# A decoder's cross-attention phase: value matmuls in two blocks of six slots instead of four of three, one masked copy instead of two

### What does this kernel compute?

```python
qh = (q @ Wq + bq).reshape(B, LQ, HEADS, D_K).transpose(0, 2, 1, 3)
kh = (k @ Wk + bk).reshape(B, LKV, HEADS, D_K).transpose(0, 2, 1, 3)
vh = (v @ Wv + bv).reshape(B, LKV, HEADS, D_K).transpose(0, 2, 1, 3)
scale = 1.0 / np.sqrt(D_K)
scores = jnp.einsum('bhqd,bhkd->bhqk', qh, kh) * scale
attn = jax.nn.softmax(scores, axis=-1)
out = jnp.einsum('bhqk,bhkd->bhqd', attn, vh)
concat = out.transpose(0, 2, 1, 3).reshape(B, LQ, D_MODEL)
return concat @ Wo + bo
```

### What does the change do?

The value matmuls stand in two blocks of six slots, after the scores of slot 7 (slots 0 to 5) and of the next batch's slot 1 (slots 6 to 11), and the ring `PT` has eight buffers instead of six. `aT` is evicted in slot 1 instead of 2, in an order that puts the two halves of each pair side by side; `aT` and `zb` lie in one tile, so that one masked copy of 128x448 in slot 4 merges both, in place of two of 128x224 in slots 3 and 4. The mask `upper` is twice as large. The groups of heads are ordered otherwise (still five of two and six of one): the maxima in slots 2 and 3 are now single. TensorE does 48 semaphore increments before its first instruction of the phase.

```diff
--- before.py
+++ after.py
@@ -66,9 +66,9 @@
     row = np.arange(128)
     batch_of = np.where(row % 32 < FB * LR, row % 32 // LR, -1)
     own_batch = (batch_of[:, None] == np.arange(FT)[None, :] // S).astype(f)
-    upper = np.repeat((row[:, None] % 32 >= DK).astype(np.int32), 2 * S, axis=1)
+    upper = np.repeat((row[:, None] % 32 >= DK).astype(np.int32), 4 * S, axis=1)
     own_rows = np.repeat((row[:, None] % LR == np.arange(LR)[None, :]).astype(f)[:, :, None], E // LR, axis=2)
-    return {"c_upper": upper.reshape(128, 2, S), "c_own_batch": own_batch, "c_own_rows": own_rows, "c_vmask": vmask, "c_ident": ident, "c_masks": np.ascontiguousarray(masks), "c_keep": keep.reshape(128, SEG * S)}
+    return {"c_upper": upper, "c_own_batch": own_batch, "c_own_rows": own_rows, "c_vmask": vmask, "c_ident": ident, "c_masks": np.ascontiguousarray(masks), "c_keep": keep.reshape(128, SEG * S)}
 
 
 def after(eng, sem, value):
@@ -791,6 +791,7 @@
 VW = DK + 1
 LOADS = 2 * len(RUNS)
 PAIRS = B // 2
+LEAD = 48
 SCE = SC + 1
 
 
@@ -806,25 +807,25 @@
     wkp, wvp = ([m.att[f"{n}{i}"] for i in range(2)] for n in ("wkp", "wvp"))
     ctxp = [[m.att[f"ctxp{j}{i}"] for i in range(2)] for j in range(2)]
     wo = sb("wo", [128, UNITS // 2, E])
-    upper = sb("upper", [128, 2, S], I32)
+    upper = sb("upper", [128, W], I32)
     idb = sb("idb", [128, 128], BF16)
     KS = [[sb(f"KS{k}{j}", [SHIFT_ROW + 1, NH, SC], BF16) if k or j else m.att["KS00"] for j in range(2)] for k in range(2)]
     QS = [[sb(f"QS{k}{j}", [SHIFT_ROW + 1, NH, S], BF16) if k or j else m.att["QS00"] for j in range(2)] for k in range(2)]
     V = [m.att["V0"], sb("V1", [128, 2, CHUNKS, NH * VW + 1])]
-    RING = 6
-    HEADS = [(0, 2), (2, 1), (3, 2), (5, 1), (6, 2), (8, 1), (9, 2), (11, 1), (12, 2), (14, 1), (15, 1)]
+    RING = 8
+    BLOCK = SLOTS // 2
+    HEADS = [(0, 2), (2, 1), (3, 2), (5, 1), (6, 2), (8, 1), (9, 1), (10, 1), (11, 2), (13, 1), (14, 2)]
     GROUPS_OF = len(HEADS)
     MAXIMA = {**{8 + g: (2, (g,)) for g in range(4)}, **{g - 4: (1, (g,)) for g in range(4, GROUPS_OF)}}
     PT = [sb(f"PT{k}", [128, W]) for k in range(RING)]
     nm = sb("nm", [S, NH], BF16)
     ones = sb("ones", [NH, SC], BF16)
     mT = sb("mT", [NH, S], BF16)
-    aT = sb("aT", [128, W])
-    zb = [sb(f"zb{i}", [128, 2, S]) for i in range(2)]
-    lz = sb("lz", [128, 2, S])
-    rz = sb("rz", [128, 2, S])
+    both = sb("both", [128, 2, 2, 2 * S])
+    aT, zb = (both[:, :, i, :] for i in range(2))
+    lz = sb("lz", [128, 2 * S])
+    rz = sb("rz", [128, 2 * S])
     aN = sb("aN", [128, 2, S])
-    by_unit = aT[:, :].rearrange("p (w r s) -> p w r s", w=2, r=2)
     r2 = sb("r2", [S, E])
     x2 = [sb(f"x2{k}", [S, E]) for k in range(2)]
     st = sb("st_a", [S, 6])
@@ -870,13 +871,13 @@
 
     def bank_of(g, i):
 
-        return 2 if g % 2 and g < GROUPS_OF - 1 else i
+        return 2 if g % 2 else i
 
     with nc.Block() as block:
         @block.sync
         def _(sp):
             sp.dma_start(wo[:, :, :], io["Wo_units"]).then_inc(s["w_here"], 16)
-            sp.dma_start(upper[:, :, :], io["c_upper"]).then_inc(s["w_here"], 16)
+            sp.dma_start(upper[:, :], io["c_upper"]).then_inc(s["w_here"], 16)
             sp.wait_ge(s["ones_done"], 2)
             sp.dma_start(KS[0][0][SHIFT_ROW:SHIFT_ROW + 1, :, :], ones[:, :]).then_inc(s["ones_in"], 16)
             sp.dma_start(KS[0][1][SHIFT_ROW:SHIFT_ROW + 1, :, :], ones[:, :]).then_inc(s["ones_in"], 16)
@@ -945,6 +946,8 @@
         @block.tensor
         def _(pe):
             pe.wait_ge(s["w_here"], NW)
+            for _ in range(LEAD):
+                apart(pe, m)
 
             def project(kind, q, i, jq, prior):
                 after(pe, *prior)
@@ -1024,11 +1027,11 @@
                             mm.then_inc(s["st_ps"], 1)
                         row_scores(0)
                         if slot == 1 and there(b - 1, B):
-                            for c in range(CHUNKS):
-                                weigh(b - 1, k if j else nk, 1 - j, SLOTS - CHUNKS + c)
-                        elif slot % CHUNKS == 1 and slot > 1 and there(b, B):
-                            for c in range(CHUNKS):
-                                weigh(b, k, j, slot - 1 - CHUNKS + c)
+                            for n in range(BLOCK):
+                                weigh(b - 1, k if j else nk, 1 - j, BLOCK + n)
+                        if slot == 1 + BLOCK and there(b, B):
+                            for n in range(BLOCK):
+                                weigh(b, k, j, n)
                         if there(b + 1, B) and slot == 7:
 
                             pe.wait_ge(s["max_done"], (b + 2) * GROUPS_OF)
@@ -1087,17 +1090,16 @@
                             after(dve, s["lz_done"], b - 1)
                             apart(dve, m)
                             for r in range(2):
-                                dve.stream_shuffle(zb[r][:, :, :], by_unit[:, :, r, :], [DK - r] * 32).then_inc(s["zb_done"], 1)
-                            dve.wait_ge(s["zb_done"], b * 4 - 2)
+                                dve.stream_shuffle(zb[:, r, :], aT[:, r, :], [DK - r] * 32).then_inc(s["zb_done"], 1)
+                        if there(b - 1, B) and slot == 4:
+                            dve.wait_ge(s["zb_done"], b * 3 - 1)
                             apart(dve, m)
-                            dve.copy_predicated(zb[0][:, :, :], upper[:, :, :], zb[1][:, :, :]).then_inc(s["zb_done"], 1)
-                        if there(b - 1, B) and slot == 4:
-                            dve.copy_predicated(by_unit[:, :, 0, :], upper[:, :, :], by_unit[:, :, 1, :]).then_inc(s["zb_done"], 1)
+                            dve.copy_predicated(both[:, 0, :, :].rearrange("p k n -> p (k n)"), upper[:, :], both[:, 1, :, :].rearrange("p k n -> p (k n)")).then_inc(s["zb_done"], 1)
                         if there(b - 1, B) and slot == 6:
                             dve.wait_ge(s["rz_done"], b)
                             after(dve, s["wo_ps"], b - 1)
-                            dve.wait_ge(s["zb_done"], b * 4)
-                            dve.tensor_tensor(aN[:, :, :], by_unit[:, :, 0, :], rz[:, :, :], ALU.mult).then_inc(s["aN_done"], 1)
+                            dve.wait_ge(s["zb_done"], b * 3)
+                            dve.tensor_tensor(aN[:, :, :].rearrange("p w s -> p (w s)"), aT[:, 0, :], rz[:, :], ALU.mult).then_inc(s["aN_done"], 1)
                         a, _, _, groups = maxima(b, j, slot, k)
                         if there(a, B):
 
@@ -1143,18 +1145,18 @@
                             after(act, s["pv_ps"], n + 1 - RING)
                             act.activation(PT[(j * SLOTS + slot) % RING][:, :], st_bank[slot % 2][:, 0:W], ACT.Exp).then_inc(s["pt_done"], 1)
                         if there(b - 1, B):
-                            if slot == 2:
+                            if slot == 1:
                                 act.wait_ge(s["pv_ps"], b * SLOTS)
                                 after(act, s["aN_done"], b - 1)
-                                act.activation(aT[:, :], pv_bank[:, 0:W], ACT.Copy).then_inc(s["aT_done"], 1)
+                                act.activation(aT.rearrange("p r (w s) -> p r w s", w=2), pv_bank[:, 0:W].rearrange("p (w r s) -> p r w s", w=2, r=2), ACT.Copy).then_inc(s["aT_done"], 1)
                             if slot == 4:
 
-                                act.wait_ge(s["zb_done"], b * 4 - 1)
-                                act.activation(lz[:, :, :], zb[0][:, :, :], ACT.Ln).then_inc(s["lz_done"], 1)
+                                act.wait_ge(s["zb_done"], b * 3)
+                                act.activation(lz[:, :], zb[:, 0, :], ACT.Ln).then_inc(s["lz_done"], 1)
                             if slot == 5:
                                 act.wait_ge(s["lz_done"], b)
                                 after(act, s["aN_done"], b - 1)
-                                act.activation(rz[:, :, :], lz[:, :, :], ACT.Exp, scale=-1.0).then_inc(s["rz_done"], 1)
+                                act.activation(rz[:, :], lz[:, :], ACT.Exp, scale=-1.0).then_inc(s["rz_done"], 1)
                             if slot == 10:
                                 act.wait_ge(s["mv_done"], b)
                                 act.activation(lnv[:, :], mv[:, 1:2], ACT.Ln, bias=m.eps[0:S, :]).then_inc(s["lnv_done"], 1)
```

### Where does the old version spend its time?

How to read it: one execution, slowest core, us unless ns; L and a number is a source line. 1 busy time by engine, 2 the same in 40 slices (tenths; PEclk the granted TensorE clock), 3 DMA queues, 4 the chain that set the end, 5 groups by cost and what they waited for, 6 DMA issues and landing times. The chain is left out here.

```text
span 1072.0 us, 28061 instructions
## 1 busy us (share of the span) xinstructions
PE 909.8 (85%) x9208; PEld 749.0 (70%) x9208; DVE 830.3 (77%) x1654; ACT 572.6 (53%) x1188; POOL 582.3 (54%) x665
## 2 busy tenths in 40 slices
PE   3588888878855699999999999999983899999996
PEld 2477777778754467777777777777652688888886
DVE  3588888888754868888888888888853978888885
ACT  0565656566422267777777777777762223333332
POOL 4668776776648645555555555556301643433333
PEclk9799999999986799999999999999996899999999
DMA  4101101010014676676767776677701100000001
GB/s 133 35 10 36 34 17 34 17 34 9 17 44 114 176 183 169 171 174 176 182 176 182 177 173 171 177 181 183 171 8 58 45 5 23 21 21 21 21 19 35
DMA packets 84276, 97.39 MB, mean 91 GB/s; under 512 B 33090, under 2 KB 77316, under 8 KB 81028
## 3 DMA queue, kind: packets, MB, share of 16 engines
q1 hardware_dynamic: 84212, 96.58, 35.2%
HBM read 68.52 MB, written 27.87 MB: 90 GB/s over the span
## 5 line engine op out<-in xcount | busy, mean ns | idle before, releaser
L1110 DVE TENSOR_REDUCE nm<-bank 112x1 bf16<-112x375 f32 (+1 forms) x352 | 244.7, 720 | 59.5 <-PE bank L1009 59.2
L1144 ACT ACTIVATE PT<-bank 128x448 f32<-128x448 f32 x384 | 206.0, 548 | 90.5 <-PE bank L1022 89.4
L1009 PE MATMUL bank<-KS,QS 126*112 126x375 bf16 x512 | 148.9, 343 | 21.4 <-DVE nm L1110 14.3
L1022 PE MATMUL bank<-QS,KS 127*128 127x112 bf16 x1536 | 140.6, 214 | 2.6 <-ACT PT L1144 2.6
L1540 POOL TENSOR_TENSOR hT<-h,hT 128x448 fp32r<-128x448 f32 x64 | 79.2, 1272 | 103.7 <-DVE hT L124 103.7
L1022 PEld LDWEIGHTS bank<-QS,KS 127*128 127x128 bf16 x1536 | 98.4, 99 | 37.9 <-ACT PT L1144 12.1
L124 POOL CAST kp<-kf 128x375 bf16<-128x375 f32 x64 | 31.8, 497 | 141.3 <-ACT kf L1179 126.3
L131 PEld LDWEIGHTS bank<-w,hT 128*112 128x112 f32 x768 | 92.0, 175 | 12.1 <-issue 6.0
L987 PE MATMUL bank<-PT,V 128*17 128x112 f32 (+1 forms) x3072 | 100.1, 263 | 0.3 <-ACT aT L1149 0.2
L131 PE MATMUL bank<-w,hT 128*112 128x256 f32 x768 | 96.6, 281 | 3.1 <-POOL hT L1540 2.8
L131 PE MATMUL bank<-xp,w 128*128 128x448 f32 x384 | 92.7, 377 | 2.5 <-DVE w L1466 2.5
(11 more groups left out here) (182 smaller groups left out, 2008.1 us busy)
## 6 DMA issues: line engine op xcount, KB each, us to landing
k_parts<-kp SPq DMA_DIRECT2D x32, 562.5 KB, 4.9
KS<-k_parts SPq DMA_DIRECT2D x32, 562.5 KB, 5.2
KS<-k_parts SPq DMA_DIRECT2D x32, 375.0 KB, 6.1
ctxr<-in_ctxT SPq DMA_DIRECT2D x32, 187.5 KB, 2.6
KS<-k_parts SPq DMA_DIRECT2D x32, 187.5 KB, 6.2
q_parts<-qp SPq DMA_DIRECT2D x16, 336.0 KB, 3.5
QS<-q_parts SPq DMA_DIRECT2D x32, 168.0 KB, 5.9
xT<-in_xT SPq DMA_DIRECT2D x16, 224.0 KB, 2.8
```

Source lines behind the costliest of these rows:

```text
L1009: mm = pe.matmul(mx_bank[bank_of(g, h - first)][0:S, 0:SC], QS[kk][jj][0:SHIFT_ROW, h, :], KS[kk][jj][0:SHIFT_ROW, h, :], start=True, stop ...
L1022: mm = pe.matmul(st_bank[slot % 2][:, i * S:(i + 1) * S], KS[k][j][:, u * 4 + i, CHUNK[c]:CHUNK[c] + 128], QS[k][j][:, u * 4 + i, :], star ...
L1110: dve.tensor_reduce(nm[:, first:first + n], src, AX.X, ALU.max, negate=True).then_inc(s["max_done"], 1)
L1144: act.activation(PT[(j * SLOTS + slot) % RING][:, :], st_bank[slot % 2][:, 0:W], ACT.Exp).then_inc(s["pt_done"], 1)
```

### How long did it take before?

| | |
|---|---|
| time, median of 3 runs | 1069.23 us (1068.42 to 1073.97) |
| profiled execution | 1074.1 us, span 1072.0 us |
| busy share of the span | PE 85%, PEld 70%, DVE 77%, ACT 53%, POOL 54% |
| mean granted TensorE clock | 0.952 |

### What was predicted before the run?

The prediction took TensorE to set the pace in the steady attention stretch (134.94 us busy of 140). Its terms, -17 - 5 + 10 + 1, summed to about -11 us, thus 1058 us, range 1046 to 1071.

### What happened to the run time?

The edit cost 0.86% of the run time.

The changed kernel takes 1080.89 us (median of 5; 1077.53 to 1081.43) against 1069.23 us before, a ratio of 1.0086 (95% interval 1.0061 to 1.0112): it is slower by about 0.9%. The profiled executions have spans of 1079.1 and 1072.0 us; the profiled execution of the kernel before was the slowest of its five, so the spans lie 7.1 us apart and not 11.7 as the medians do.

A forecast was written before the change was run, and what follows sets the result against it.

The forecast's parts named there:

- TensorE sets the pace, so a shorter list of its work comes through 32 times.: Steady attention stretch: TensorE busy 134.94 us of 140, one batch about every 13.85 us; VectorE counts only where TensorE waits.
- Two blocks fewer save 0.54 us a batch at their edges, 17 us.: Value blocks: about 0.10 us lost going in, 0.17 coming out; two fewer save 0.54 us a batch, 17 us over 32.
- VectorE starves in the long blocks, 0.3 us a batch, 10 us.: Slots 7 and 1: the 1.3 us block feeds neither maxima nor exponentials; TensorE waits later, 0.3 us a batch, 10 us.
- The forecast's own other side, 1077 us: Blocks' hunger and a masked copy near 1.5 us put VectorE on the path, 0.9 us more a batch; slower 0.12.
- the estimate of 0.7 to 1.2 us: VectorE's masked copy of twice the length, replacing copies of 946 and 499 ns, takes 0.7 to 1.2 us.
- The single masked copy and the order of the maxima give 5 us.: Score weight loads' wait for maxima (18.4 us in 350) shrinks by perhaps 0.15 us a batch, 5 us in all.
- The increments and the larger mask cost about 1 us.: The larger mask and the 48 increments at the start are worth about 1 us against the change.

The follow-up runs named there:

- three blocks: Changed kernel with three value blocks, in slots 1 and 4 (three slots each) and slot 10 (a block of six): 1061.40 us, ratio 0.9894.

### Why was the prediction wrong?

**The main cause.** The value matmuls were not only work for TensorE, they were the work it did while others finished something that its next matmul needs. In four blocks of three slots two of the blocks stood ahead of projections, in slots 4 and 10. In two blocks of six slots TensorE reaches these projections too early: the one projection bank has not been emptied by ScalarE. The projections' weight loads wait 1.8 us a batch for it (before 0.02) and the matmuls themselves 0.64 us. During the long blocks of 1.34 us VectorE and ScalarE also get nothing new (VectorE's wait for row scores 2.8 us a batch, before 1.7), and TensorE then waits 0.20 us a batch for VectorE's maxima. With the four blocks put back and all else of the change kept, both waits together fell from 0.85 us a batch to 0.01, the kernel took 1050.38 us, 2.0% less than before, with a period of 13.00 us a batch instead of 14.06. With the two blocks, the larger ring and the 48 increments alone put into the kernel before it took 1097.22 us, 2.3% more, period 14.76 instead of 13.91. Merging the blocks thus costs 0.85 to 1.06 us a batch, and in the changed kernel some 30 us (1080.89 less 1050.38). The rest of the change brings 19 to 22 us, and what is left is the measured loss of 11.7 us.

**"TensorE sets the pace, so a shorter list of its work comes through 32 times."** This rested on 134.94 us of busy time in 140. It was taken for work, and it was partly waiting. With four blocks and the rest of the change the same matmuls take 13.00 us a batch, where before they took 13.91, with the busy share higher still (139.46 of 140). Half of these 0.91 us was idle time in plain sight (5.06 us in 140, 0.50 us a batch); the other half lay under the bars, which add up to 13.41 us a batch before and 12.95 us with four blocks. The ends of the bars are modelled, and one of 112 columns that is issued every 22 ns in a block is booked at 260 ns, so a small gap can vanish under them. The Trainium skill says in "Perfetto Trace Analysis", section "Identifying the Most-Contended Engine", that matmul busy time is a poor measure of how near TensorE is to its limit, and that the busy share of the weight loads is a better one. The first half agrees with this case. The second is not borne out by it: the weight loads were busy 101.63 us of 140 before, 100.37 after and 106.03 in the fastest kernel, but the matmuls' shares put these three in the same order, and with ScalarE emptying the projection bank first the loads were busy 104.43 us at a period of 13.76 us, more than the 103.05 us of three blocks at 13.48 us.

**"Two blocks fewer save 0.54 us a batch at their edges, 17 us."** The edges are real: the time under the value matmuls' bars fell from 3.1 to 2.7 us a batch, and the idle time of weight loads without a releaser, at the blocks and the projections behind them, from 0.8 us to under 0.1 us. But it was time at the very places where TensorE otherwise waited for ScalarE. Whether any of it reached the end cannot be told apart: merging as a whole, forecast to bring 7 us net (17 less 10), cost some 30 us.

**"VectorE starves in the long blocks, 0.3 us a batch, 10 us."** This is the step that failed. It was guessed and not read from rows, and it was looked for at VectorE alone, with no term for ScalarE and the projection bank. What stands in its place is a loss of 0.85 to 1.06 us a batch, net of what the edges give. One part is the projection bank: with ScalarE made to empty it before the exponential of the slot, the changed kernel took 1069.96 us instead of 1080.89. The other is VectorE, the path that the forecast did name: in that kernel TensorE's matmuls waited 0.86 us a batch for the maxima, and with the two blocks alone in the kernel before 0.77 us for the maxima and 0.57 us at the projection bank. How the loss divides between the two is open, as each wait hides part of the other. That a block can cover other waits too was seen with three blocks, none of them in slot 7: TensorE waited 0.41 us a batch for VectorE's last maxima at their transpose, and the kernel took 1061.40 us. This last wait is no part of the measured loss, as the changed kernel has a block in slot 7. The forecast's own other side, 1077 us, had nearly the right size but put VectorE on the path with a masked copy near 1.5 us; that copy took 0.87 us, inside the estimate of 0.7 to 1.2 us, and in the changed kernel the loads that wait for maxima waited less than before (8.4 us in 350, from 18.4).

**"The single masked copy and the order of the maxima give 5 us."** The direction was right, the size was not: with four blocks kept, these parts, the sooner eviction and the ring together bring 19 to 22 us and a period 0.91 us shorter. The weight loads' wait for the maxima, of which the forecast took a part away, went wholly, from 18.4 to 0.2 us in 350. Which of the parts brings how much was not tried. The masked copy itself took 0.66 us there (the middle one of 26), where the two took 0.95 + 0.50 us.

**"The increments and the larger mask cost about 1 us."** The first residual addition of the phase comes 0.93 us later, near the forecast, though without the increments it comes 2.9 us sooner than with them. What was missed is what the increments do: without them the changed kernel took 1127.35 us, as TensorE stands still for about 11.2 us in each of four passes of the loop.

### What carries over to other kernels?

Before merging or moving a stretch of TensorE work, look at what stands right behind each piece of it and when that matmul's bank or operand becomes ready; the piece may be the cover of that wait. Here the weight loads stood idle for 0.2 to 0.3 us at each edge between kinds of matmul, and with the blocks gone the matmuls at the same places waited 0.3 to 0.4 us for a bank that was not yet empty. When several parts are changed at once, time each alone: here one part worth 2% was hidden under another that cost 3%.

### What did the runs show of the hardware?

A masked copy of VectorE and a subtraction of GpSimd hold each other up, and a few hundredths of a microsecond decide who waits. In the loop of the kernel before the subtraction starts first, and the copy takes 1.09 us:

```profile
584.30 0.85 POOL L1232 TENSOR_TENSOR kp<-kr,kp 128x375 bf16<-128x375 f32 x1
584.33 1.09 DVE L1093 COPY_PREDICATED zb<-upper,zb 128x224 f32<-128x224 int32 x1
```

Behind the loop the copy starts first and takes 0.42 us, while the subtraction takes 1.04 us:

```profile
749.60 0.42 DVE L1093 COPY_PREDICATED zb<-upper,zb 128x224 f32<-128x224 int32 x1
749.66 1.04 POOL L1232 TENSOR_TENSOR kp<-kr,kp 128x375 bf16<-128x375 f32 x1
```

The Trainium skill, "SBUF — State Buffer", section "SBUF: two separate sides", says that the two engines share a pair of ports as an exclusive lock for a whole instruction, where VectorE reads two inputs from SBUF and GpSimd reads it too. The traces agree: in the first pair the copy ended 0.27 us after the subtraction did, in the second the subtraction ended 0.68 us after the copy.

The same instructions of a loop can carry a gap of 11.2 us per pass or none, and 48 cheap instructions ahead of it decide: four periods of 26.1 to 26.6 us instead of 14.06 us made a kernel of 1127.35 us out of one of 1080.89 us when they were left out. The kernel before has neither the 48 nor the gap. The Trainium skill, "Runtime: NRT & Kernel Launch", section "Instruction fetch mechanics", says that instructions are fetched in blocks in sequence, and that a taken branch to a target outside the blocks at hand waits for a fetch. That the gap comes once per pass and goes with 48 more instructions ahead fits this; what was fetched when is in no trace here.
